# Causal attention with a gated FFN: another order of the query chunks, V of four chunks ahead of the attention, and FFN work tied to TensorE's steps

### Which function is being tuned?

```python
def _L0_attn_ref(x, qkv_weights):          # 16 heads of 64, S = 4096, D = 1024
    qkv = jnp.einsum('bsd,de->bse', x, qkv_weights)
    ...
    a = jnp.einsum('aib,ajb->aij', q, k) / scale        # scale = sqrt(64)
    tril = jnp.tril(jnp.ones((S, S), dtype=x.dtype))[None]
    a = tril * a + NEG_INF * (1.0 - tril)
    a = jax.nn.softmax(a, axis=-1)
    heads = jnp.einsum('aij,ajb->aib', a, v)
    ...
def _L0_ffn_ref(x, weight_q, weight_scale, bias):
    # each token is quantized to int8 by its own maximum, then
    out = x_q @ weight_q.T * x_scale * weight_scale + bias
    ...
x = L0_attn_x                              # (4, 4096, 1024), float32
xn = _layernorm(x, axis=-1)
s = _L0_attn_ref(xn, L0_attn_qkv_weights)
g = _silu(_L0_ffn_ref(xn, L0_ffn_weight_q, L0_ffn_weight_scale, L0_ffn_bias))
x = x + s * g
```

### What does the change do?

The chunks are taken in the order 3 0 4 1 5 2 6 7. V of the first chunk of the order and of all below it (16 groups) and Q of that chunk are computed in the first part; the load of Wv is issued two tiles earlier. All other groups of V and Q run in halves. The tokens of the FFN follow the new order, and the table of blocks is (0, 0, 4, 2, 5, 4, 7, 10) in the order of the chunks. The FFN's work on the other engines comes after a number of TensorE's group steps, or at the latest a number of units later, where it came a fixed number of units later. The pace counts a diagonal unit as 0.2 of a unit, where it was 0.6.

```diff
--- before.py
+++ after.py
@@ -24,8 +24,8 @@
 NE = 6
 NQ = 5
 NX = 6
-WHOLE = 3
-FFN = (0, 0, 0, 2, 4, 6, 8, 12)
+ORDER = (3, 0, 4, 1, 5, 2, 6, 7)
+FFN = (0, 0, 4, 2, 5, 4, 7, 10)
 LAG, HOLD = 3, 1
 
 
@@ -47,8 +47,8 @@
         self.seq = []
 
 
-        self.units = [(c, h, w) for c in range(NC) for h in range(NH) for w in range(2 * c + 2)]
-        self.group = {(c, h): n for n, (c, h) in enumerate((c, h) for c in range(NC) for h in range(NH))}
+        self.units = [(c, h, w) for c in ORDER for h in range(NH) for w in range(2 * c + 2)]
+        self.group = {(c, h): n for n, (c, h) in enumerate((c, h) for c in ORDER for h in range(NH))}
         self.ends = {}
         for u, (c, h, w) in enumerate(self.units):
             self.ends[c, h] = u
@@ -118,7 +118,7 @@
 
     def token(self, n):
 
-        return (n - 4) % self.NT
+        return 4 * ORDER[n // 4 - 1] + n % 4
 
     def residuals(self):
 
@@ -139,9 +139,11 @@
                   ("tr", 1), ("cast", 2), ("cast", 3), ("stats", 2), ("stats", 3), ("norm", 2)):
             add(e)
 
-        soon = {20 + j: ("v", j) for j in range(4)}
-        soon.update({27 + f: ("q", 0, f) for f in range(NPAIR)})
-        self.soon = set(soon.values())
+        NV = 4 * ORDER[0] + 4
+        over = min(NV, 20)
+        soon = [(NT - over + over * j // NV, ("v", j)) for j in range(NV)]
+        soon += [(max(NT - NPAIR + f, NV - 1), ("q", ORDER[0], f)) for f in range(NPAIR)]
+        self.soon = {e for i, e in soon}
         for i in range(NT):
             if 2 <= i + 1 < NT:
                 add(("tr", i + 1))
@@ -154,9 +156,10 @@
                 add(("scat", i - 1))
             if i + 4 < NT:
                 add(("stats", i + 4))
-            if i in soon:
-                add(soon[i])
-            for at, kind in ((8, "wv"), (16, "wq"), (28, "w8"), (31, "cst")):
+            for at, e in soon:
+                if i == at:
+                    add(e)
+            for at, kind in ((6, "wv"), (16, "wq"), (28, "w8"), (31, "cst")):
                 if i == at:
                     add((kind,))
         add(("scat", NT - 1))
@@ -171,19 +174,20 @@
 
         def add(e, by, after=-1):
             if e not in self.soon:
-                whole = e[0] in ("v", "q") and (e[1] // 4 if e[0] == "v" else e[1]) < WHOLE
-                groups.append({"e": e, "w": 0.45 if e[0] == "xt" else 1.75 if whole else 2.0, "by": by,
-                               "after": after, "half": not whole})
-
-        for c in range(NC):
+                groups.append({"e": e, "w": 0.45 if e[0] == "xt" else 2.0, "by": by, "after": after})
+
+        for m, c in enumerate(ORDER):
             for f in range(NPAIR):
-                before = NPAIR * c + f - NQ
-                after = self.ends[before // NPAIR, 2 * (before % NPAIR) + 1] if before >= 0 else -1
+                before = NPAIR * m + f - NQ
+                after = self.ends[ORDER[before // NPAIR], 2 * (before % NPAIR) + 1] if before >= 0 else -1
                 add(("q", c, f), min(at[c, 2 * f, 0] - 5, at[c, 0, 2 * c + 1] if f else NU), after)
-            for j in range(4):
-                add(("v", 4 * c + j), at[c, 0, 2 * c + (j in (1, 2))])
-        dues = [at[c, 0, 0] + (NH * (2 * c + 2) - (12 if c == NC - 1 else 0)) * (j + 1) // FFN[c] - 4
-                for c in range(NC) for j in range(FFN[c])]
+            if c > max(ORDER[:m], default=-1):
+                for j in range(4 * max(ORDER[:m], default=-1) + 4, 4 * c + 4):
+                    add(("v", j), at[c, 0, j // 2 if j < 4 * c else 2 * c + (j % 4 in (1, 2))] - 12)
+        dues = []
+        for c, many in zip(ORDER, FFN):
+            length = NH * (2 * c + 2) - (16 if c == ORDER[-1] else 0)
+            dues += [at[c, 0, 0] + length * (j + 1) // many - 4 for j in range(many)]
         for n, by in enumerate(dues):
             add(("xt", n), by - 6)
             add(("f", n), by, self.ends[self.token(n) // 4, NH - 1] + LAG if n >= 4 else -1)
@@ -193,41 +197,42 @@
     def second_part(self):
         NT, NC, units, seq = self.NT, self.NC, self.units, self.seq
         NU = len(units)
-        room = [1.0 if w < 2 * c else 0.6 for c, h, w in units]
+        room = [1.0 if w < 2 * c else 0.2 for c, h, w in units]
         groups = self.fillers()
         have = set(self.soon)
         open_group = []
         later = []
         gated = set()
         outs = []
-        now = {"u": -1, "end": -9, "whole": -9}
-
-        def later_upto(upto):
-            for item in sorted(it for it in later if it[0] <= upto):
-                if item not in later:
-                    continue
-                later.remove(item)
-                kind, n = item[1]
-                if kind == "th":
-                    seq.append(("th", n))
-                    later.append((now["u"] + 2, ("gate", n)))
-                elif kind == "pq":
-                    seq.append(item[1])
-                    later.append((now["u"] + 2, ("xtq", n)))
-                elif kind == "xtq":
-                    pass
-                elif kind != "gate":
-                    seq.append(item[1])
-                elif n >= 4:
+        now = {"u": -1, "end": -9, "steps": 0}
+
+        def fire(item):
+            later.remove(item)
+            kind, n = item[2]
+            if kind == "gate":
+                if n >= 4:
                     seq.append(("gt", n))
                 else:
                     seq.append(("gm", n))
                     gated.add(n)
                     flush()
+            elif kind != "xtq":
+                seq.append((kind, n))
+            if kind == "pq":
+                after(99, 2, "xtq", n)
+
+        def after(steps, upto, kind, n):
+
+            later.append((now["steps"] + steps, now["u"] + upto, (kind, n)))
+
+        def later_due():
+            for item in list(later):
+                if item in later and (item[0] <= now["steps"] or item[1] <= now["u"]):
+                    fire(item)
 
         def all_later(kinds):
-            while any(it[1][0] in kinds for it in later):
-                later_upto(min(it[0] for it in later if it[1][0] in kinds))
+            while any(it[2][0] in kinds for it in later):
+                fire(next(it for it in later if it[2][0] in kinds))
 
         def flush():
 
@@ -236,25 +241,22 @@
 
         def prepare(n):
             if n + 1 < NT:
-                later.append((now["u"] + 1, ("pl", n + 1)))
+                after(0, 1, "pl", n + 1)
             if n < NT:
-                for ahead, kind in ((1, "pn"), (3, "pm"), (5, "pq")):
-                    later.append((now["u"] + ahead, (kind, n)))
+                after(0, 1, "pn", n)
+                after(3, 4, "pm", n)
+                after(10, 7, "pq", n)
 
         def begin(g):
             groups.remove(g)
             e = g["e"]
-            if g["half"] and e[0] != "xt":
+            if e[0] != "xt":
                 open_group.extend(e + (half, k) for half in (0, 1) for k in range(8))
-            elif e[0] == "xt":
+            else:
                 all_later(("pl", "pn", "pm", "pq"))
                 seq.append(e)
                 now["end"] = now["u"]
                 prepare(e[1] + 1)
-            else:
-                seq.append(e)
-                have.add(e)
-                now["whole"] = now["u"]
 
         def step():
             e = open_group.pop(0)
@@ -262,11 +264,13 @@
             if e[0] == "f" and part == (0, 7):
                 all_later(("th", "gate"))
             seq.append(e)
+            now["steps"] += 1
             if part == (1, 7):
                 have.add(key)
                 now["end"] = now["u"]
                 if e[0] == "f":
-                    later.append((now["u"] + 4, ("th", e[1])))
+                    after(2, 4, "th", e[1])
+                    after(6, 7, "gate", e[1])
 
         def pace(u):
 
@@ -286,10 +290,10 @@
             if g["e"][0] in ("xt", "f"):
                 first = next(h for h in groups if h["e"][0] in ("xt", "f"))
                 if first is not g or g["e"][0] == "xt" and any(
-                        it[1][0] == "pq" or it[1][0] == "xtq" for it in later):
+                        it[2][0] in ("pq", "xtq") for it in later):
                     return False
 
-            if now["end"] > u - (2 if g["half"] else 1) or g["half"] and now["whole"] > u - 2:
+            if now["end"] > u - 2:
                 return False
             return g["after"] < u
 
@@ -310,7 +314,7 @@
                 for f in range(NPAIR):
                     demand(("q", c, f))
                 seq.append(("no", self.group[c, h]))
-                if c == NC - 1 and h % 2:
+                if c == ORDER[-1] and h % 2:
                     outs.append(h // 2)
                     flush()
 
@@ -324,22 +328,25 @@
             demand(("q", c, h // 2))
             seq.append(("sc", u))
             pend.append(u)
-
-            if not any(units[v][2] == 2 * units[v][0] + 1 for v in pend[:-1]):
-                later_upto(u)
```

(27 more changed lines are left out.)

### Where does the old version spend its time?

The page is one execution under the profiler, slowest core; times in us unless marked ns, Lnnn a source line. Parts: engine busy times, 40 slices in busy tenths (PEclk is TensorE's granted clock), DMA queues, the critical chain, the costliest instruction groups (busy, mean ns, idle before and its releaser), DMA issues.

```text
span 754.1 us, 33034 instructions; the slowest of 8 cores (743.4 to 754.1 us)
## 1 busy us (share of the span) xinstructions
PE 603.9 (80%) x13888; PEld 448.8 (60%) x13888; DVE 392.9 (52%) x737; ACT 579.2 (77%) x660; POOL 237.7 (32%) x346
## 2 busy tenths in 40 slices
PE   2899998888887887868987787967888887775773
PEld 2788763445665666746765565755666665554552
DVE  2787734643336334564265653267546536656632
ACT  3565424567998898879989797976989897886893
POOL 2677423211112101331043431133332215343422
PEclk9999999999999999989999999987999998999997
DMA  7889543000010001221112131122213302424120
GB/s 241 262 192 276 154 108 104 23 17 9 17 46 30 10 24 32 65 86 39 45 58 93 59 115 44 39 70 87 81 69 111 100 3 86 143 69 155 38 82 30
DMA packets 31409, 62.45 MB, mean 83 GB/s; under 512 B 3360, under 2 KB 14624, under 8 KB 31264
## 3 DMA queue, kind: packets, MB, share of 16 engines
q1 hardware_dynamic: 27712, 56.64, 23.4%
q0 software_dynamic: 3120, 3.15, 2.7%
q10 hardware_dynamic: 432, 0.56, 0.3%
HBM read 49.32 MB, written 8.39 MB: 77 GB/s over the span
## 4 chain that ended last, share of the span: by engine, by line
PE 42%; ACT 18%; issue 16%; DVE 16%; POOL 4%; DMA 2%; DVEq 1%; SPq 1%; POOLq 0%; ACTq 0%
ACT eT L748 17%; PE pm L769 10%; PE sT L864 8%; PE sT L804 8%; PE O L888 7%; PE pm L845 4%; DVE mv L624 3%; DVE oS L692 2%; PE pm L789 2%; DVE z L672 2%; PE O L845 2%; DVE x L635 2%; DMA xst<-x 2%; POOL x L577 2%; DVE th L679 1%
## 5 line engine op out<-in xcount | busy, mean ns | idle before, releaser
L748 ACT ACTIVATE eT<-sT 128x1024 bf16<-128x1024 f32 (+1 forms) x576 | 510.3, 961 | 109.6 <-PE sT L864 104.4
L864 PE MATMUL sT<-qT,kT 64*128 64x512 bf16 (+3 forms) x1152 | 227.9, 374 | 51.9 <-ACT eT L748 45.1
L888 PEld LDWEIGHTS O<-v_aug,eT 64*128 64x128 bf16 x8448 | 220.6, 96 | 64.6 <-issue 33.7
L888 PE MATMUL O<-v_aug,eT 64*128 64x65 bf16 x8448 | 236.9, 193 | 20.3 <-POOL eT L589 8.3
L589 POOL TENSOR_SCALAR_AFFINE_SELECT eT<-eT 128x256 bf16<-128x256 bf16 x128 | 55.7, 439 | 275.4 <-ACT eT L748 274.8
L864 PEld LDWEIGHTS sT<-qT,kT 64*128 64x128 bf16 x1152 | 71.1, 96 | 106.3 <-issue 98.4
L769 PE MATMUL pm<-w8s,xqT 64*128 64x256 bf16 x1024 | 98.4, 288 | 6.9 <-PE pm L769 3.1
L692 DVE TENSOR_REDUCE oS<-O 128x260 f32<-128x520 f32 x64 | 44.7, 699 | 94.4 <-PE O L888 93.8
L601 POOL TENSOR_TENSOR xnT<-xnT,xres 128x512 f32<-128x512 f32 x32 | 45.0, 1406 | 111.4 <-DVE xnT L682 102.8
L581 POOL TENSOR_TENSOR z<-z,biaB 128x512 f32<-128x512 f32 x32 | 41.6, 1300 | 81.5 <-DVE z L672 81.0
L804 PE MATMUL sT<-Wk,xnT 128*64 128x256 bf16 x1024 | 65.3, 282 | 1.2 <-ACT Wk L720 1.2
(11 more groups left out here) (54 smaller groups left out, 504.2 us busy)
## 6 DMA issues: line engine op xcount, KB each, us to landing
xst<-x SPq DMA_DIRECT2D x32, 512.0 KB, 8.5
x<-x SPq DMA_DIRECT2D x32, 512.0 KB, 3.8
xres<-xr SPq DMA_DIRECT2D x32, 256.0 KB, 3.2
out<-xnT SPq DMA_DIRECT2D x32, 256.0 KB, 2.1
qT<-qT SPq DMA_DIRECT2D x64, 64.0 KB, 2.0
Wq<-wk SPq DMA_DIRECT2D x2, 512.0 KB, 9.4
w8s<-wk SPq DMA_DIRECT2D x2, 512.0 KB, 11.0
Wv<-wv POOLq DMA_DIRECT2D x1, 1024.0 KB, 21.3
```

The lines of the kernel that those rows point to most:

```text
L748: a.activation(eT[u % NE][:, used], sT[u % 2][:, used], AF.Exp, scale=0.125).then_inc(s_exp, 1)
L864: ins = t.matmul(sT[u % 2][:, base + o:base + 512], kT[64 * r:64 * r + 64, at:at + 2, :].rearrange("p a m -> p (a m)"), qT[64 * r:64 * r + ...
L888: ins = t.matmul(O[:, r, 65 * it:65 * it + 65], eT[u % NE][64 * r:64 * r + 64, base + 128 * it:base + 128 * it + 128], v_aug[64 * r:64 * r ...
```

### What were the times without the change?

| | |
|---|---|
| median of 3 executions | 754.96 us (754.24 to 776.97) |
| the profiled execution | 755.72 us, span of its slowest core 754.1 us |
| spans of the 8 cores | 743.4 to 754.1 us |
| TensorE matmul busy | 603.9 us (80%) |
| ScalarE busy | 579.2 us (77%) |
| VectorE busy | 392.9 us (52%) |
| GpSimd busy | 237.7 us (32%) |
| DMA, mean over the span | 83 GB/s |
| chain that ended last | PE 42%, ACT 18%, issue 16%, DVE 16%, POOL 4% |

### Faster or slower?

The edit cost 2.5% of the run time.

The changed kernel took 772.3 us (median of 4 executions) against 754.6 us before; the ratio is 1.0254 with an interval of 1.021 to 1.0298. It is slower. A median counts every execution, and a ratio leaves out the slow ones, in which the cores of one die ran at a lower granted clock.)

The account below looks back on a forecast made before the run. The prediction took TensorE as full in the first part, then ScalarE's exponentials (510.3 us) as the limit, with TensorE nearly as full. It summed 755 + 23 - 19 - 12 - 5 = 742 us, range 726 to 760.

Parts of the forecast that it names:

- 23 us later at the start: First part: twelve V groups moved there, where nothing hides them, start the attention about 12 x 1.9 = 23 us later.
- 19 us back as TensorE loses the V groups: Attention: V and Q groups on TensorE fall from 56 (146 us) to 44, all in halves (127 us), giving back 19 us.
- 12 us back among the small chunks: Early attention: small chunks come between large ones, the first bringing 64 units without demand for V; 12 us back.
- roughly 16 us lost early: Small chunks at the start: the forecast's figure for time lost there, of which it gave back 12 us.
- 5 us back in the last chunk: Last chunk: fewer FFN blocks, spread by TensorE's steps, remove perhaps 5 of the 13 us lost in 660 to 720 us.
- Ten FFN blocks instead of twelve, spread by TensorE's steps: Last chunk: the stated reason for removing perhaps 5 of the 13 us lost in 660 to 720 us.
- The strongest way to the other side: Attention: exponentials and FFN's dependent steps pace it, moved groups free nothing: 755 + 23 - 5 = 773 us; slower by over 2%: 0.13.

### Why was the prediction wrong?

I forecast 742 us, faster. From 755 us I added 23 us for the V groups that now stand ahead of the attention. I took off 19 us as TensorE loses them in the attention, 12 us as the small chunks come between large ones, and 5 us in the last chunk. The time was 772.3 us, against 754.6 us before.

**The main cause.** The change moved 22 us of V work ahead of the attention, and this is the smaller part of the loss. With the twelve V groups ahead and nothing else the kernel took 762.6 us (ratio 1.0086). With all later groups in halves besides, it took 755.5 us (ratio 0.9999, interval 0.9979 to 1.002), so there the groups came back in full. What lost the time is the rest of the rescheduling: how FFN's work is timed, the pace on the diagonal, and the order of the chunks with its table. It made the attention 16.5 us longer than in the kernel with V ahead and halves (617.4 against 600.9 us), and 18.0 us of long gaps between exponentials were added (77.6 against 59.6 us); against V ahead alone the two figures are 12.0 and 12.3 us. I had counted this rescheduling as a gain.

The shares of the three parts do not add. The new timing of FFN's work cost most in the old order: in the kernel before it gave 773.6 us (ratio 1.0214), and with V ahead and halves 772.0 us against 755.5 us. In the new order with 0.6 for a diagonal unit, the same timing cost only 3 to 4 us (767.1 against 763.2 us, ratios 1.0138 and 1.0100), and with 0.2 none. The order cost 7.7 us under the old timing. The pace of 0.2 cost 5 to 9 us in the new order (772.3 against 767.1 us, ratios 1.0254 and 1.0138) and gained 4 us in the old one.

**What a gap is.** VectorE's part of the timeline of the changed kernel, around one gap of 3.7 us between two exponentials (start, length, then line and operation):

```profile
354.78 1.22 DVE L632 TENSOR_REDUCE mv<-x 128x1 f32<-128x1024 f32 x1 [1.24 <-POOL x L585]
356.10 0.15 DVE L634 TENSOR_SCALAR mv<-mv 128x1 f32<-128x1 f32 x1
...
357.16 0.69 DVE L687 SCALAR_TENSOR_TENSOR th<-th,z 128x512 f32<-128x512 f32 x1
358.02 0.69 DVE L690 TENSOR_TENSOR xnT<-xnT,th 128x512 f32<-128x512 f32 x1 [0.17 <-DVE th L687]
358.63 0.75 DVE L643 TENSOR_SCALAR x<-x,mv 128x1024 f32<-128x1024 f32 x1
359.56 1.50 DVE L648 TENSOR_SCALAR xqb<-x 128x1024 bf16<-128x1024 f32 x1 [0.17 <-DVE x L643]
360.97 0.74 DVE L680 SCALAR_TENSOR_TENSOR z<-pm,xsc,wscB 128x512 f32<-128x512 f32 x1
```

The same stretch on GpSimd and on TensorE:

```profile
358.86 1.63 POOL L609 TENSOR_TENSOR xnT<-xnT,xres 128x512 f32<-128x512 f32 x1 [4.20 <-DVE xnT L690]
```

```profile
358.52 0.44 PE L896 MATMUL O<-v_aug,eT 64*128 64x65 bf16 x16
361.97 0.61 PE L823 MATMUL pm<-idb_s,xqb 64*128 64x64 bf16 x16 [3.01 <-DVE z L680]
362.51 0.61 PE L872 MATMUL sT<-qT,kT 64*128 64x512 bf16 x2
```

Call the FFN block just finished n. The maximum of block n + 1, the gate of block n - 1 and the quantizing of block n + 1 stand one behind another on VectorE for 6.2 us (354.78 to 360.97), and the eviction `z` of block n stands behind them. TensorE has the transposes of block n + 1 at the head of its program, which need the bank (`pm`) that `z` must empty. It waits 3.0 us, and the scores stand behind the transposes, so ScalarE has nothing to do. TensorE's own work is small in this: the gap is a queue behind a queue.

With V ahead, halves and the old timing, VectorE did the same work for a block that follows a Q or V group:

```profile
504.35 1.22 DVE L625 TENSOR_REDUCE mv<-x 128x1 f32<-128x1024 f32 x1 [0.64 <-POOL x L578]
...
506.53 0.75 DVE L636 TENSOR_SCALAR x<-x,mv 128x1024 f32<-128x1024 f32 x1
507.46 0.69 DVE L641 TENSOR_SCALAR xqb<-x 128x1024 bf16<-128x1024 f32 x1 [0.17 <-DVE x L636]
508.73 0.75 DVE L673 SCALAR_TENSOR_TENSOR z<-pm,xsc,wscB 128x512 f32<-128x512 f32 x1 [0.57 <-PE pm L770]
...
513.38 0.69 DVE L680 SCALAR_TENSOR_TENSOR th<-th,z 128x512 f32<-128x512 f32 x1 [1.98 <-ACT th L742]
514.25 0.69 DVE L683 TENSOR_TENSOR xnT<-xnT,th 128x512 f32<-128x512 f32 x1 [0.17 <-DVE th L680]
```

Here VectorE waits for TensorE before `z` (0.57 us), not the reverse, and the gate comes 5 us later. This is not owed to the timing alone. The kernel before, under the old timing, had such gaps too: there TensorE waited 31.3 us for `z` ahead of transposes, and 21.2 us after the change (slowest cores).

A second kind of gap stands at the end of a head, where GpSimd masks the last two units. GpSimd and TensorE of the changed kernel, about 20 us later:

```profile
380.58 1.64 POOL L609 TENSOR_TENSOR xnT<-xnT,xres 128x512 f32<-128x512 f32 x1 [3.85 <-DVE xnT L690]
382.17 1.22 POOL L597 TENSOR_SCALAR_AFFINE_SELECT eT<-eT 128x256 bf16<-128x256 bf16 x2
```

```profile
380.17 0.40 PE L872 MATMUL sT<-qT,kT 64*128 64x512 bf16 x2
383.18 0.33 PE L896 MATMUL O<-v_aug,eT 64*128 64x65 bf16 x10 [2.61 <-POOL eT L597]
```

The masks stand behind the residual addition, and TensorE waits 2.6 us for them.

**Where the gaps are.** For every unit whose step was more than 1 us too long (mean of the cores) I took what TensorE waited for longest in it. The sums of what these steps have too much, in us, with each pair under the old and the new timing:

| TensorE waited for | before | new timing alone | V ahead, halves | the same, new timing | new order, 0.6, old timing | the same, new timing | the change |
|---|---|---|---|---|---|---|---|
| FFN's eviction `z` | 33.5 | 32.6 | 25.2 | 21.5 | 22.7 | 16.7 | 28.6 |
| evictions of Q and V | 3.7 | 5.0 | 14.4 | 15.7 | 21.1 | 20.4 | 19.5 |
| GpSimd's masks | 3.9 | 13.5 | 3.9 | 14.3 | 6.7 | 13.2 | 9.4 |
| VectorE's sum over `O` at a head's end (`oS`) | 6.0 | 9.0 | 2.5 | 7.8 | 1.7 | 7.9 | 5.5 |
| the rest | 29.8 | 34.2 | 10.5 | 13.6 | 9.3 | 9.7 | 10.6 |
| all | 76.8 | 94.3 | 56.6 | 72.9 | 61.4 | 67.9 | 73.5 |

The new timing adds the same kind each time: the waits at the ends of heads, for masks and for `oS`, grew by 12.6, 15.7 and 12.7 us in the three pairs, and those for `z` did not grow. (The middle pair also differs in that V is due 12 units earlier and FFN's blocks of the last chunk 4 units earlier.) The old timing kept FFN's other work away from the ends of heads and the new one does so much less, which would put an FFN step of GpSimd or VectorE ahead of a mask or of `oS`, as in the second gap above. No run changed this rule alone. In the change against V ahead and halves, every kind of wait for VectorE and GpSimd is larger.

What stands next to what matters too. In ten of the eleven kernels (the one left out is the old order with V not ahead), the unit in which an FFN block's transposes stand was 1.1 us longer than usual where the group ahead was an FFN block too (mean of 231 cases), and 0.1 us where it was a Q or V group (89 cases). This is no mark of the change, though: the long gaps at units with an FFN block ahead are 30.5 us before, 16.4 us with V ahead and halves, 18.0 us with the new timing besides, and 19.7 us after the change. Chunk 6 shows the extremes. It took 109.1 us with V ahead and halves, with none of its 8 blocks behind another, and 130.9 us with the new timing besides, with 8 of 9. With V ahead and whole groups, under the old timing, 7 of 9 stood behind another and it took 122.1 us, so 13.0 of the 21.8 us need no new timing. The window of one core over chunk 6, and its TensorE's waits in it, at 109.1 us:

```profile
489.00:597.00 108.00, 91.83 (x2549) 71.20 (x2541) 61.75 (x117) 103.05 (x119) 34.60 (x38) 1.00 0.23 76
```

```profile
PE sT L865 <- ACT eT L749: 9.7, 30, 0.5
PE O L889 <- issue: 2.6, 3, 0.9
...
PE pm L770 <- DVE z L673: 0.3, 1, 0.3
PE pm L816 <- DVE qT L665: 0.3, 1, 0.3
```

And at 130.9 us:

```profile
483.00:614.00 131.00, 102.08 (x2558) 76.59 (x2558) 70.87 (x129) 105.89 (x122) 40.86 (x42) 0.91 0.23 74
```

```profile
PE sT L872 <- ACT eT L756: 7.1, 28, 0.5
PE pm L823 <- DVE z L680: 4.8, 5, 2.1
PE O L896 <- POOL eT L597: 4.5, 3, 3.6
PE pm L777 <- DVE qT L672: 2.7, 1, 2.7
PE pm L777 <- DVE v_aug L662: 2.6, 1, 2.6
PE pm L777 <- DVE z L680: 2.5, 1, 2.5
PE pm L777 <- PE pm L777: 1.5, 9, 0.2
PE O L896 <- DVE oS L700: 1.4, 1, 1.4
```

In the first the waits for VectorE's evictions are 0.6 us, and ScalarE is busy for 103.05 of 108 us. In the second the waits for VectorE's evictions are 12.6 us, for `oS` 1.4 us and for GpSimd's masks 4.5 us. The granted clock was 1.00 and 0.91: some stretches of the second at 1.2 GHz instead of 2.4 GHz. What that costs shows in the timeline of the changed kernel. Behind the wait of 3.0 us, from 361.2 to 367.9 us, the granted clock was 0.50, and a pair of scores matmuls there took 0.61 us (362.51 us), against 0.40 us at the full clock (380.17 us).

That the gaps come from how FFN's steps fall among the masks, the evictions and one another is read from these comparisons; no run changed one of these alone. Why the order costs 7.7 us under the old timing, and why timing and order together cost less than their sum, stays open. So does the share of the clock, and which is cause and which effect: in the attention it stood at 1.2 GHz for 75 us after and 58 us before, median of the cores, for 58 us in the changed kernel with 0.6 on the diagonal and with V ahead and halves, and for 75 us with the new timing alone.

**The terms of the sum, one by one.**

- 23 us later at the start: right. The first exponential came 22.3 us later (136.4 against 114.1 us, median of the cores).
- 19 us back as TensorE loses the V groups: the size was right by itself. With V ahead alone the attention was 16.5 us shorter, with halves besides 21.0 us. The reason is not borne out. I priced halves at 1 us more than whole groups since they hold TensorE longer. The kernel with them was 7 us faster, by how the fillers of chunk 6 came to stand. That the size came out right is luck in part: in the attention, what TensorE waits for counted for more than its sum of work.
- 12 us back among the small chunks: chunks 0 and 1 together gave back 11.1 us (48.2 against 59.3 us), but 5.4 us of that came with V ahead alone, which the 19 us hold already. The "roughly 16 us lost early" from which I took the 12 stand in no row; the rows have 10.8 us in 120 to 140 us. And I took nothing for what the new places do to the others: chunks 2 and 3 lost 10.5 us, so the term was worth about nothing.
- 5 us back in the last chunk: 10.9 us came back (130.0 against 140.9 us).
- The step that failed is the one that has no price in the sum. "Ten FFN blocks instead of twelve, spread by TensorE's steps" was the only place where the new timing appeared, and as a gain; the pace of 0.2 appeared nowhere, and the order only as a gain. The runs showed that these three together made the attention 16.5 us longer than with V ahead and halves alone. Chunks 5 and 6 lost more than that: they took 238.3 us together, against 228.5 us before and 212.8 us with V ahead and halves. The waits that they add are not for TensorE's own work but for the masks, the sums at the ends of heads and the evictions, which stand behind FFN's steps on GpSimd and VectorE.

The strongest way to the other side that I named gave 773 us, right in time and wrong in cause: it said that the groups taken out would free nothing, and they freed 16.5 of the 22.6 us that they had cost, and with halves 21.0 of 21.5 us.

### What carries over to other kernels?

When one engine's program mixes filler groups into a stream that another engine lives on, price a rescheduling by the queues that each filler stands in front of or behind, not by the sum of its work: a group that needs a bank which a busy engine must still empty stops everything behind it, and so does a mask that stands behind an addition. Keep such side work away from the points where the stream depends on the same engine. Look for the gaps in the stream (here steps over 1 us too long, which were 60 to 100 us in eleven kernels, where all smaller ones were 45 to 55 us) and for what stands at the head of the program at each. And run the parts of such a change one by one: here one part with halves was free, and the whole was 2.5% slower. Take a gain or loss of 1% from one such edit with care: an edit of eight groups in chunks 1 and 2 moved chunk 6 by 13 us.

### What did the runs show of the hardware?

The quantizing step on VectorE (`xqb`, 128 x 1024, fp32 to bf16) nearly always had one of two durations, with nothing else changed: 0.69 us alone and 1.50 us where one of GpSimd's additions ran over it. On all cores before and after the change, each of those over 1.3 us had 0.94 to 0.96 us of such an addition over it, and none of those at 0.69 us had any. The multiplication just ahead of it (`x`, fp32 to fp32, same size) never took over 0.75 us with such an overlap. The line of `xqb` in the kernel before, and with the new timing alone (least, median and greatest ns):

```profile
L640 DVE TENSOR_SCALAR xqb<-x x32: 693/696/1504, 145.5 to 717.3; 128x1024 bf16<-128x1024 f32 x32
```

```profile
L648 DVE TENSOR_SCALAR xqb<-x x32: 693/1496/1504, 128.4 to 734.9; 128x1024 bf16<-128x1024 f32 x32
```

It took over 1.3 us in 15 of 32 cases before, in 22 with the new timing alone, in 18 after the change, and in 9 with V ahead and halves under the old timing. In the first gap shown above GpSimd's residual addition (358.86 us, 1.63 us long) runs over its first 0.9 us. The Trainium skill, "GPSIMD Engine Reference", section "1. Specifications", says that GpSimd shares its SBUF interfaces with VectorE and contends with VectorE's instructions in a 2-port mode or with two SBUF inputs. The trace agrees that the two contend, with 0.69 and 1.50 us; in which mode VectorE ran the instruction, no view shows. After the change it was the residual addition in all 18 such cases of the slowest core. So a schedule that puts the gate right ahead of the quantizing makes GpSimd's addition land on the quantizing, 0.8 us longer in a queue that TensorE waits for.

I had also not expected how regular the attention is between the gaps: unit after unit at 0.90 to 0.92 us, alike on the eight cores, and gaps that come at the same unit on all of them (the first one shown above took 4.3 to 4.4 us from start to start on every core). So they are made by the plan, not by chance.
